# Graph network on one core: the bounds table made between the gathers and the mark counting, the mark counting in two halves, and the wait for the last count store moved to the first convolution

## The diff under test

In `find_rows` the bounds table and the scaled weights are made right after the masks, ahead of the wait for the fine marks. The marks then have two semaphores, one for gathers 0 to 6 and one for 7 to 13, and cast, comparisons and reduction are done for each half by itself. In `count_edges` GpSimd no longer waits for the stored counts at its end; SyncE and VectorE wait for them at the start of the first `convolve_counts`. The sum of the degrees (which says whether the counts are whole) is made before the last pair's work instead of behind it, and the degrees are read back from DRAM inside `count_edges` instead of in `norm_degrees`.

```diff
@@ find_rows, GpSimd
-                    ).then_inc(near_landed, 16)
+                    ).then_inc(near_landed[j // HALF], 16)
@@ find_rows, VectorE
                 consts.make_masks(dve)
-                dve.wait_ge(near_landed, 16 * JG)
-                dve.tensor_copy(near_f[:], near_i[:]).then_inc(made, 1)
-                dve.wait_ge(made, 3)
-                for k in range(OWN):
-                    last = dve.tensor_tensor(
-                        near_lt[:, :, k, :], near_f[:],
-                        own[:].rearrange("p (j k) -> p j k", k=OWN)[:, :, k:k + 1].to_broadcast([P, JG, FINE]),
-                        ALU.is_lt)
-                last.then_inc(made, 1)
-                dve.wait_ge(made, 4)
-                dve.tensor_reduce(near[:], near_lt[:], AX.X, ALU.add).then_inc(made, 1)
-                dve.wait_ge(made, 5)
+                bounds.work_out(dve)
+                consts.scale_weights(dve)
+                for half in range(2):
+                    js = slice(half * HALF, (half + 1) * HALF)
+                    dve.wait_ge(near_landed[half], 16 * HALF)
+                    dve.tensor_copy(near_f[:, js], near_i[:, js]).then_inc(made, 1)
+                    dve.wait_ge(made, 3 + 3 * half)
+                    for k in range(OWN):
+                        last = dve.tensor_tensor(
+                            near_lt[:, js, k, :], near_f[:, js],
+                            own[:].rearrange("p (j k) -> p j k", k=OWN)[:, js, k:k + 1].to_broadcast([P, HALF, FINE]),
+                            ALU.is_lt)
+                    last.then_inc(made, 1)
+                    dve.wait_ge(made, 4 + 3 * half)
+                    dve.tensor_reduce(near[:, js], near_lt[:, js], AX.X, ALU.add).then_inc(made, 1)
+                dve.wait_ge(made, 8)
                 dve.tensor_tensor(row_i[:].rearrange("p (j k) -> p j k", k=OWN), near[:],
                                   quad_f[:, :, None].to_broadcast([P, JG, OWN]), ALU.add).then_inc(rows_ready, 1)
-                bounds.work_out(dve)
-                consts.scale_weights(dve)
@@ count_edges, GpSimd
-                for i in range(2):
-                    pool.wait_ge(stored[i], 16 * ((PAIRS - i + 1) // 2))
@@ count_edges, SyncE
                 sp.wait_ge(degree_stored, 16)
+                sp.dma_start(degree_rows[:], degree_dram[0:NB * P].rearrange("(b p) -> b p", p=P)
+                             ).then_inc(degree_stored, 16)
+                sp.wait_ge(degree_stored, 32)
@@ count_edges, VectorE: inside the loop over pairs m
-                dve.wait_ge(degree_ready, PAIRS)
-                dve.tensor_reduce(total[:], degree[:], AX.X, ALU.add).then_inc(total_ready, 1)
+                    if m == PAIRS - 2:
+                        dve.wait_ge(degree_ready, PAIRS)
+                        dve.tensor_reduce(total[:], degree[:], AX.X, ALU.add).then_inc(total_ready, 1)
@@ count_edges, TensorE: inside the loop over units
+                    if at == UNITS_OF // 2 and m == PAIRS - 1:
+                        pe.wait_ge(total_ready, 1)
+                        pe.wait_ge(kept, PAIRS)
+                        pe.matmul(turned[:, 0, 0:1], ones[:], total[:], start=True, stop=True).then_inc(all_ready, 1)
                 for u in range(ALL - LAG, ALL):
                     sum_over(u)
-                pe.wait_ge(total_ready, 1)
-                pe.wait_ge(kept, PAIRS)
-                pe.matmul(turned[:, 0, 0:1], ones[:], total[:], start=True, stop=True).then_inc(all_ready, 1)
@@ norm_degrees, SyncE and TensorE
-                sp.dma_start(rows[:], degree_dram[0:NB * P].rearrange("(b p) -> b p", p=P)).then_inc(landed, 16)
-                pe.wait_ge(landed, 16)
-                pe.transpose(turned[:, 0:NB], rows[:], c.ident[0:NB, 0:NB]).then_inc(turned_ready, 1)
+                pe.transpose(turned[:, 0:NB], degree_rows[:], c.ident[0:NB, 0:NB]).then_inc(turned_ready, 1)
@@ convolve_counts, SyncE ahead of its loads, VectorE (dve) ahead of its first memset
+                if scaled is not None:
+                    for i in range(2):
+                        sp.wait_ge(c.counts_stored[i], 16 * ((PAIRS - i + 1) // 2))
+                if scaled is not None:
+                    for i in range(2):
+                        dve.wait_ge(c.counts_stored[i], 16 * ((PAIRS - i + 1) // 2))
```

More of the change, by code:

```diff
@@ L364, in find_rows @@
         near_landed = c.near_landed
+        HALF = JG // 2
         consts = Constants(nc, ctx, c, w)
@@ L465, in _, with count_edges @@
                 pe.transpose(vec_turned[:, 0:NB], vec_rows[:], c.ident[0:NB, 0:NB]).then_inc(vec_ready, 1)
-def count_edges(nc, c, pairs_of_edges, row_i, own, degree_dram, a_dram):
+def count_edges(nc, c, pairs_of_edges, row_i, own, degree_dram, degree_rows, a_dram):
     ctx = ExitStack()
@@ L682, in _, with norm_degrees @@
                         keep(m + 2)
-def norm_degrees(nc, c, edges, degree_dram):
+def norm_degrees(nc, c, edges, degree_rows):
     ctx = ExitStack()
@@ L707, in norm_degrees @@
         root = sb("root", [P, 2, HI])
-        rows = sb("rows", [NB, P])
         counts = ctx.enter_context(nc.psum_tensor("s_counts", [P, 2, 512], F32))
         turned = ctx.enter_context(nc.psum_tensor("s_turned", [P, 512], F32))
-        ends_landed, chain, hot_ready, counts_ready, group_past, done, root_ready, turned_ready, landed = [
+        ends_landed, chain, hot_ready, counts_ready, group_past, done, root_ready, turned_ready = [
             sem(n) for n in ("ends_landed", "chain", "hot_ready", "counts_ready", "group_past", "done", "root_ready",
-                             "turned_ready", "landed")]
+                             "turned_ready")]
         LINKS = 3
@@ L1870, in gnn_kernel @@
         c.past_semaphores = []
-        c.near_landed = ctx.enter_context(nc.semaphore("near_landed"))
+        c.near_landed = [ctx.enter_context(nc.semaphore(f"near_landed{j}")) for j in range(2)]
         c.staged_landed = [ctx.enter_context(nc.semaphore(f"staged_landed{j}")) for j in range(4)]
@@ L1888, in gnn_kernel @@
         c.slow_groups = sb("c_slow_groups", [1, 1], I32)
-        with nc.sbuf_tensor("row_i", [P, NB], I32) as row_i, nc.sbuf_tensor("own", [P, NB], F32) as own:
+        with nc.sbuf_tensor("row_i", [P, NB], I32) as row_i, nc.sbuf_tensor("own", [P, NB], F32) as own, \
+                nc.sbuf_tensor("degree_rows", [NB, P], F32) as degree_rows:
             find_rows(nc, c, w, coarse, fine, dst_groups, node_vec, bounds_dram, base_dram, row_i, own)
-            count_edges(nc, c, pairs_of_edges, row_i, own, degree_dram, a_dram)
-        norm_degrees(nc, c, edges, degree_dram)
+            count_edges(nc, c, pairs_of_edges, row_i, own, degree_dram, degree_rows, a_dram)
+            norm_degrees(nc, c, edges, degree_rows)
         with nc.sbuf_tensor("acc_0", [D, NB + 1, P], F32) as acc:
```

## What the kernel has to compute

```python
def _degree_norms(src, dst):
    ones = jnp.ones((src.shape[0],), dtype=jnp.float32)
    deg_out = jax.ops.segment_sum(ones, src, num_segments=N)
    deg_in = jax.ops.segment_sum(ones, dst, num_segments=N)
    return jnp.maximum(deg_out, 1.0) ** (-0.5), jnp.maximum(deg_in, 1.0) ** (-0.5)

def _gcn_conv(x, src, dst, dout, din, W, b):
    m = (x * dout[:, None])[src]
    agg = jax.ops.segment_sum(m, dst, num_segments=N)
    return agg * din[:, None] @ W + b

h = _gcn_conv(_gcn_conv(x, src, dst, dout, din, W1, b1), src, dst, dout, din, W2, b2)
x = _layernorm(x + h)
# then: messages from edge_attr_64 through two matrices and a silu, times rows of x by src,
# summed by dst, turned by cos and sin of an angle per node, and a second _layernorm
```

## The kernel as it stood

| | |
|---|---|
| time, median of 3 | 8013.74 us (8012.34 to 8013.79) |
| profiled execution, its own time | 8018.21 us |
| span of its trace | 8016.4 us |
| TensorE busy | 6962.7 us (87%) |
| VectorE busy | 4770.4 us (60%) |
| ScalarE busy | 3998.0 us (50%) |
| GpSimd busy | 3369.4 us (42%) |
| mean granted clock of TensorE | 0.888 of full speed |

### Its profile

One profiled execution on the slowest core, in us unless ns is written; L12 is line 12 of the kernel. 1 busy time (PEld: TensorE's weight loads), 2 busy tenths in 40 slices (PEclk: granted clock), 3 DMA queues, 4 the chain that ended last, 5 costly groups with the idle time before them and its releaser, 6 DMA issues. The chain is left out here.

```text
span 8016.4 us, 127276 instructions
## 1 busy us (share of the span) xinstructions
PE 6962.7 (87%) x39386; PEld 5762.6 (72%) x39387; DVE 4770.4 (60%) x8495; ACT 3998.0 (50%) x7572; POOL 3369.4 (42%) x3516
## 2 busy tenths in 40 slices
PE   5999996999997999997788888888888888888884
PEld 3666664788886788886677777777777777777774
DVE  7999996333334333335666666666666666666666
ACT  4999995666664666665322222222222222222224
POOL 2111110000001000001777777777777777777774
PEclk9999998999998999999888788888888878878886
DMA  3666666555554555555333333333333333333323
GB/s 71 139 141 141 135 139 153 154 145 145 145 145 132 146 145 146 146 145 160 96 81 81 81 81 81 81 82 82 81 81 81 81 81 81 81 81 81 81 76 104
DMA packets 623441, 884.05 MB, mean 110 GB/s; under 512 B 197341, under 2 KB 511164, under 8 KB 616912
## 3 DMA queue, kind: packets, MB, share of 16 engines
q1 hardware_dynamic: 496126, 496.93, 22.2%
q0 software_dynamic: 114320, 377.25, 20.2%
q10 hardware_dynamic: 12738, 6.40, 0.3%
HBM read 684.41 MB, written 195.81 MB: 110 GB/s over the span
## 5 line engine op out<-in xcount | busy, mean ns | idle before, releaser
L1470 POOL DMA_INDIRECT t_rows<-table,t_ends x3224 | 3041.9, 944 | 1009.2 <-issue 965.7
L909 ACT ACTIVATE c_wide_act<-c_raw 128x1024 fp32r<-128x1024 uint8 (+1 forms) x1400 | 1457.9, 1044 | 650.3 <-PE c_sums L980 643.2
L961 DVE CAST c_wide_dve<-c_raw 128x1024 fp32r<-128x1024 uint8 (+1 forms) x1400 | 770.7, 552 | 1356.0 <-PE c_sums L980 1355.5
L1569 PEld LDWEIGHTS t_sums<-t_hot,t_msg_ad 128*128 128x128 f32 x6464 | 917.6, 224 | 906.1 <-issue 905.4
L980 PE MATMUL c_sums<-c_wide_act,c_parts 128*128 128x512 f32 (+1 forms) x5600 | 1483.9, 387 | 75.1 <-DVE c_parts L945 68.3
L1569 PE MATMUL t_sums<-t_hot,t_msg_ad 128*128 x6464 | 955.7, 311 | 617.5 <-DVE t_hot L1657 616.6
L1482 ACT ACTIVATE t_scal_t<-t_turned 128x512 f32<-128x512 f32 x403 | 240.6, 597 | 2200.0 <-PE t_turned L1530 2195.1
L980 PEld LDWEIGHTS c_sums<-c_wide_act,c_parts 128*128 128x128 f32 x5600 | 1043.9, 189 | 294.8 <-issue 84.9
L1624 DVE TENSOR_TENSOR t_ge<-t_rows,t_edge 128x768 f32<-128x768 f32 x403 | 384.5, 954 | 1422.2 <-DMA t_rows<-table,t_ends 1415.4
L980 PE MATMUL c_sums<-c_wide_dve,c_parts 128*128 128x512 f32 (+1 forms) x4200 | 1168.2, 387 | 0.0
L677 ACT ACTIVATE a_a_sb<-a_sums 128x784 bf16<-128x784 f32 x1568 | 1140.7, 944 | 24.8 <-PE a_sums L645 24.5
(11 more groups left out here) (198 smaller groups left out, 6014.1 us busy)
## 6 DMA issues: line engine op xcount, KB each, us to landing
c_raw<-a_dram SPq DMA_DIRECT2D x672, 448.0 KB, 3.5
a_dram<-a_a_sb POOLq DMA_DIRECT2D x49, 3136.0 KB, 18.2
t_scal<-in_edge_attr SPq DMA_DIRECT2D x403, 256.0 KB
t_rows<-table,t_ends POOLq DMA_INDIRECT x3224
t_ends<-in_edges SPq DMA_DIRECT2D x403, 8.0 KB
t_attrs<-in_edge_attr SPq DMA_DIRECT2D x403, 16.0 KB
c_raw<-a_dram SPq DMA_DIRECT2D x28, 224.0 KB, 2.5
table<-n_out SPq DMA_DIRECT2D x24, 256.0 KB, 2.3
```

The source lines that it names most:

```text
L909: act.activation(to, of, ACT.Copy).then_inc(act_wide, 1)
L961: dve.tensor_copy(to, of).then_inc(dve_wide, 1)
L1470: pool.indirect_dma_start(out=rows[:, slot, t, :], out_offset=None, in_=table, in_offset=bass.IndirectOffsetOnAxis(ap=ends[:, slot, t:t + ...
L1569: pe.matmul(sums[:, of, 0:WIDE], msg_ad[:, slot % 2, t, :], hot[:, of, t, :], start=t == 0, stop=t == T - 1)
```

## On the chip

The kernel needs nearly the same time, 0.36% less.

The changed kernel took 7984.84 us (median of 7 runs, 7982.41 to 7987.55) where the kernel before took 8014.43 us (median of 7, 8012.34 to 8016.62): a ratio of 0.9964, 95% interval 0.9954 to 0.9974, or 29.6 us off. The forecast was 7967 us, with 7960 to 7984 as its range. The profiled execution's span went from 8016.4 to 7983.8 us; the two traces differ by 3 us more than the medians.

The account below looks back on a forecast made before the run. Two short stretches, each held by one engine or transfer, bound the change: VectorE at the start, the last count store at the end of counting. 29.3 + 17.5 = 46.8 us off 8013.7 gives 7967 us, range 7960 to 7984.

Parts of the forecast that it names:

- The first stage's term: Start of the kernel: bounds and weights, 12.2 us, fill VectorE's 17.66 us idle and the DRAM trip is hidden; 29.3 us gained.
- The second stage's term: End of counting: norm stage runs beside the last store, so the convolution starts at about 1314, not 1331.6; 17.5 us gained.
- with the wait moved it starts at about 1294: End of counting: the norm stage starts at about 1294, after the last store's issue at 1292.1, where it was 1312.7.
- the case in which the second gain shrinks to some 2.5 us: End of counting: only the block's end holds GpSimd's store; the time is then 7982 us; no chance of its own given.
- A second step of the same term: Norm stage: its small load of edges shares the DMA engines with the store; 1 to 4 us allowed.
- The longest landing of four stores, 20.0 us: End of counting: the longest landing is taken to be the last store's, so it lands at 1312.1 us.
- the norm stage was to be 1.9 us shorter: Norm stage: without its own load of the degrees it needs about 17 us where it takes 18.9.
- the added work did not slow the gathers' issue: Start: feared that VectorE's added work slows GpSimd's gather issue beyond the idle time; with block's end failing too, about 8030 us.

## Review

### Why the prediction was right in its first half and wrong in its second

**The main cause of the 29.6 us is the start of the kernel.** The bounds table and the weights now fill VectorE's wait for the gathered marks, and the table's way through DRAM runs under the mark counting. The counting starts 28.7 us earlier (64.04 against 92.72 us), of 32.6 us that the span lost. With bounds and weights put back behind the marks and everything else left, the kernel took 8012.0 us beside 8020.17 us of the kernel before, and the counting started at 84.53 us. With the marks in one piece and the rest left, the kernel took 7997.59 us beside 8018.63 us, and the counting started at 72.73 us. So the order is worth about 20 us and the two halves 8 to 9.

**The first stage's term was right.** The prediction put 12.2 us of work into 17.66 us of idle time, added 0.8 us for the cuts, and came to 29.3 us; 28.7 us were measured. The work did end at 34.3 us (34 was forecast), the marks' own at 63.2. One thing was not foreseen, and the halves hid it. The bounds' store to DRAM now runs beside the last gathers of marks, and the slowest gather took 6.3 us to land in place of 2.7. Their landing, 44.5 us at the latest (38.20 and 6.3), comes before the second half's work, which begins at 48.72 us, so nothing waited. With the marks in one piece VectorE did wait, until 43.87 us in place of 39.60.

**The second stage's term was wrong: 17.5 us were forecast, 2.5 us measured** (2.0 from the store's issue to the norm stage, 0.5 in the norm stage). The step that failed is "with the wait moved it starts at about 1294": the norm stage was to start 2 us after the last count store's issue, once GpSimd's written wait was gone. The runs show in its place that the end of the counting block waits for the transfer that GpSimd has issued, with or without a wait written in the program. In the changed kernel the norm stage starts 18.64 us after the store's issue, 2.1 us after its landing. With the block's end told not to wait for GpSimd's queue it started 1.26 us after the issue. With a store of the same size issued by SyncE, as plain bytes without the cast (the last pair's counts are left out there), and the block's end untouched, it started 1.39 us after. With the written wait put back it started 20.63 us after, so a wait on the landing ahead of the block's end costs 2.0 us, and that is what its removal gave. Why the two waits, one behind the other, cost these 2.0 us more than one stays open. The prediction had named this as the case in which the second gain shrinks to some 2.5 us and the time is 7982 us; the kernel took 7984.84 us. It was given too little weight: in the rows of the kernel before, the written wait and the block's own stand at the same place.

**A second step of the same term was wrong too, hidden behind the first.** For the norm stage's load of edges beside the store, 1 to 4 us were allowed. With the block's end out of the way those 8 KB took 14.5 us to land, where they take 1.8 us alone in the changed kernel, and landed with the store, 0.2 us after it. The convolution then started only 4.0 us earlier than in the changed kernel, and the kernel took 7987.53 us beside 8020.17 us of the kernel before, a time that does not set it apart from the changed kernel. Only with the edges loaded before the store as well did the convolution start 17.3 us earlier; that kernel took 7972.53 us beside 8018.63 us, 46.1 us off. The forecast's 46.8 us was thus near the price of a change that removes both holds, and this one removes neither. Even there the terms are not the forecast's: in that kernel's trace the stretch from the store's issue to the convolution is 20.4 us shorter than in the kernel before, where 17.5 were forecast.

The trace without the wait at the block's end shows how the small load is held. Its 144 records and the store's 144 are spread over the 16 DMA engines, 9 and 9 on each. The engines serve one large record of the store, some 25 KB, and then one small record of the edges, a turn about every 1.9 us. From the load's issue to its first records 4.1 us went by; in the next 8.9 us only 66 of them got through between the store's, and with the store's last large record done the other 78 followed within 1.2 us. No run here varied the number of records. The Trainium skill, page "DMA: Bandwidth & Descriptors", section "Queues, rings and completion order", says that a DMA engine takes turns between its queues, but changes over only after a whole packet, typically of 9 to 17 descriptors. The trace agrees on the turns and differs on their length: here a turn is one record. The load behind SyncE's own store (6.9 us, landing with it) stood in the same queue as the store and says nothing on turns between queues.

**Two smaller slips.** The longest landing of four stores, 20.0 us, was taken for the last one's. It landed after 16.5 us, as the view narrowed to it shows. The sum did not hang on it, but a sign was lost: with the right landing, 1308.6 us, some 4 us lie between the store's landing and the next stage in the kernel before, where VectorE stood idle for only 0.31 us at this block's end when the last store was SyncE's. That the end does something of its own about GpSimd's store could have been asked there. And the norm stage was to be 1.9 us shorter without its load of the degrees, but was 0.5 us shorter. Up to the first use of the edges it is 1.65 us shorter, but its 32 matmuls in one loop took 7.12 us in place of 6.09. The windows of the two traces over these matmuls have TensorE's granted clock, the figure behind the busy times, at 0.61 before and 0.51 after, where 0.5 is the lower level, 1.2 GHz. Ahead of them TensorE had been nearly idle for some 25 to 30 us in both.

```profile
1322.20:1328.40 6.20, 6.09 (x32) 5.93 (x32) 0.01 (x2) 0.00 (x0) 0.00 (x0) 0.61 0.00 0
```

```profile
1289.50:1296.70 7.20, 7.10 (x32) 6.90 (x32) 0.04 (x1) 0.00 (x0) 0.00 (x0) 0.51 0.00 0
```

The 1.0 us does not belong to the change at this place: in the kernel with the marks in one piece, whose counting and norm stages are those of the changed kernel, the same 32 matmuls took 6.08 us, and in the other kernels 6.30 to 6.97. What puts the rise of the clock where it is stays open.

### What to carry to other kernels

A wait moved out of a stage gives little (2.0 us here) while the stage's end still waits for the same transfer: before pricing such a move, ask what else at that boundary stands behind the engine that issued it, and issue the transfer from elsewhere, or tell the block's end not to wait; the stage that reads the data must then wait for it, as the first convolution does here. Then ask which small load the next stage begins with, since a few KB issued behind megabytes can land with them, and put it ahead of the large transfer. Where an engine idles for a gather, independent work that starts a long round trip through DRAM belongs in that gap: it gives its own length, as far as the gap holds it, and the round trip's.

### What the runs showed of the hardware that was not expected

- A block's end waits for GpSimd's outstanding transfer: 18.64 us from issue to the next stage with it, 1.26 us without. It does not wait for SyncE's: 1.39 us with 3136 KB in flight.
- 8 KB loaded on SyncE's queue while GpSimd's 3136 KB store was in flight took 14.5 us to land, and 1.8 us without the store. The engines took turns between the two queues record by record, one of some 25 KB and one small one about every 1.9 us.
- The same 3136 KB landed 9.5 us after issue as plain bytes from SyncE, and 16.5 us after issue with a cast from GpSimd. The two differ in queue and in the cast, and no run parts them.
- Small transfers can delay each other as well. The bounds' store runs beside the gathers of marks in the changed kernel and in the one with the marks in one piece, and the longest landing of a gather is 6.3 and 7.7 us there; in the kernel before and in the one with bounds and weights put back, where it comes after them, it is 2.7 and 3.5 us. This is the view of tile w_near_i, all 14 gathers, before and then with the bounds' store beside them and the marks in one piece:

```profile
DMA to landing us min/median/max: 2.4/2.5/2.7
```

```profile
DMA to landing us min/median/max: 2.4/2.6/7.7
```

- GpSimd's issue of a gather took 0.94 us while VectorE reduced the bounds, and up to 1.82 us while VectorE compared marks in halves. So the added work did not slow the gathers' issue; the comparisons did, which begin at 34.98 us here, before the last gather is issued, and at 40.73 us in the kernel before.
